# A graph layer's node phase: picks by half tiles of 64 nodes, the output bias as a row, loads in pairs

### Which function is being tuned?

```python
e = edge_attr @ W_e + b_e
m = concatenate([x[dst], x[src], e]) @ W_pre + b_pre      # one row per edge
deg, s1, s2 = segment_sum(1, dst), segment_sum(m, dst), segment_sum(m * m, dst)
mean = s1 / max(deg, 1)
std = sqrt(relu(s2 / max(deg, 1) - mean * mean) + 1e-5)
mx, mn = segment_max(m, dst), segment_min(m, dst)         # 0 where a node has no edge
aggr = concatenate([mean, std, mx, mn])
log_deg, avg_log = log(max(deg, 1) + 1), mean(log(deg + 1))
out = concatenate([x, aggr, aggr * (log_deg / avg_log), aggr * (avg_log / log_deg)])
out = (out @ W_post + b_post) @ W_lin + b_lin
return layernorm(x + out)
```

### What was edited?

- A tile of nodes is halved to 64. A group has 8 windows (`Q`) of 112 rows, one row per partition, in place of 4 windows of 256 rows, two per partition; a window whose count is over 112 sets the flag of the general path. The one-hot block of a group has 8 x 64 columns in place of 8 x 128, and each pick is one product with 64 columns of weights that writes 64 of the 128 partitions.
- The output bias is a 113th row of every window, put there once in the prologue, that every node picks; the bias matmul of the output product is gone.
- SyncE loads indices once for four groups, and edge attributes, x and output once for two. Each such load waits for the later of the groups whose buffers it fills.
- The table of windows in the prologue has 25 x 32 entries in place of 25 x 16, and its counting uses one-hots of blocks of 4 in place of 8. The general path (not taken with these inputs) is adapted.

```diff
-WIN = 2 * P
+HALF = P // 2
+Q = G // HALF
+WIN = 112
-TA, TB = 25, 16
+TA, TB, TC = 25, 32, 4
-LAG_OH, LAG_XS, LAG_Y, LAG_SUM, LAG_NORM, LAG_OUT = (LAG_WIN + 1, LAG_WIN + 2, LAG_WIN + 3, LAG_WIN + 4,
-                                                     LAG_WIN + 5, LAG_WIN + 6)
+LAG_X, LAG_OH, LAG_XS, LAG_Y, LAG_SUM, LAG_NORM, LAG_OUT = (LAG_WIN + 1, LAG_WIN + 1, LAG_WIN + 2, LAG_WIN + 3, LAG_WIN + 4,
+                                                            LAG_WIN + 5, LAG_WIN + 7)
...
                 def load_indices(t):
-                    after(sp, gathered, t.back(SLOTS), 16 * K)
-                    sp.dma_start(idx[t.slot][:, :], dram(src, first_edge(t), [[K, P], [1, K]])).then_inc(idx_in[t.slot], 16)
+                    at = first_edge(t)
+                    after(sp, gathered, t.back(1), 16 * K)
+                    sp.dma_start(idx[:, :, :].rearrange("p s k -> p (s k)"),
+                                 dram(src, at, [[SLOTS * K, P], [1, SLOTS * K]])).then_inc(idx_in, 16)
 
                 def load_edges(t):
                     at = first_edge(t)
-                    after(sp, q_done, t.back(SLOTS))
-                    sp.dma_start(XT[t.slot][F:P, :], dram(attr, at, [[EP, F], [1, G]])).then_inc(attr_in[t.slot], 16)
+                    after(sp, q_done, t.back(SLOTS - 1))
+                    sp.dma_start(XTS[F:P, t.slot:t.slot + 2, :].rearrange("p s e -> p (s e)"),
+                                 dram(attr, at, [[EP, F], [1, 2 * G]])).then_inc(attr_in[t.slot], 16)
...
                     t = i.back(-AHEAD - 1)
                     if t.within(NG):
-                        load_indices(t)
-                        load_edges(t)
+                        if t.slot == 0:
+                            load_indices(t)
+                        if t.slot % 2 == 0:
+                            load_edges(t)
...
-                            lo_row[0:1, 0, bass.ds(t.number * K, K)], engines=[mybir.EngineType.SP],
-                            min_val=0, max_val=EP, skip_runtime_bounds_check_because="clamped on the chip")
+                            lo_row[0:1, 0, bass.ds(t.number * Q, Q)], engines=[mybir.EngineType.SP],
+                            min_val=0, max_val=EP * ROW, skip_runtime_bounds_check_because="clamped on the chip")
                         after(sp, sel_done, t.back(SLOTS))
...
-                        for q in range(K):
-                            sp.dma_start(WINB[t.slot][:, q, :],
-                                         dram(rows_d, los[q] * ROW, [[2 * ROW, P], [1, 2 * ROW]])).then_inc(win_in[t.slot], 16)
-                        after(sp, xn_turned, t.back(SLOTS))
+                        sp.sem_inc(windows_begun, 1)
+                        for q in range(Q):
+                            sp.dma_start(WINB[t.slot][0:WIN, q, :],
+                                         dram(rows_d, los[q], [[ROW, WIN], [1, ROW]])).then_inc(win_in[t.slot], 16)
+                    t = i.back(LAG_X)
+                    if t.within(NG) and t.slot % 2 == 0:
                         n = t.number
-                        if not isinstance(n, int) or n < NG - 1:
-                            sp.dma_start(X4[t.slot][:, :, 0, :], dram(x, n * (G * F), [[F, P], [P * F, K], [1, F]])).then_inc(x_in[t.slot], 32)
+                        at = first_node(t)
+                        after(sp, xn_turned, t.back(SLOTS - 1))
+                        to = shared_x[:, t.slot:t.slot + 2, :].rearrange("p s (k u f) -> p (s k) u f", k=K, u=4)
+                        if not isinstance(n, int) or n < NG - 2:
+                            sp.dma_start(to[:, :, 0, :], dram(x, at, [[F, P], [P * F, 2 * K], [1, F]])).then_inc(x_in[t.slot], 32)
...
                     t = i.back(LAG_OUT)
-                    if t.within(NG):
+                    if t.within(NG) and t.slot % 2 == 0:
                         n = t.number
-                        after(sp, o_done, t)
+                        after(sp, o_done, t.back(-1))
...
                 pool.wait_ge(tiles_made, 1)
-                for b in range(TB):
-                    last = nc.gpsimd.tensor_scalar(oh_b[:, :, b, :], tb_b[:, :].rearrange("p (i c) -> p i c", c=8), float(b), None, ALU.is_equal)
+                for b in range(TB // 2):
+                    last = nc.gpsimd.tensor_scalar(oh_b[:, :, b, :], tb_b[:, :].rearrange("p (i c) -> p i c", c=TC), float(b), None, ALU.is_equal)
...
                     if n == 1:
+                        for b in range(TB // 2, TB):
+                            each(V.tensor_scalar(oh_b[:, :, b, :], tb_b[:, :].rearrange("p (i c) -> p i c", c=TC), float(b), None, ALU.is_equal))
...
-                        after(dve, win_in, t, 16 * K)
+                        after(dve, win_in, t, 16 * Q)
                         after(dve, sel_done, t.back(SLOTS))
-                        V.scalar_tensor_tensor(OH[t.slot].rearrange("p q w n -> p (q w) n"),
-                                               WINB[t.slot].rearrange("p k (w c) -> p (k w) c", w=2)[:, :, KEY_:KEY_ + 1].broadcast_to([P, 2 * K, P]),
-                                               group_base_c[:, bass.ds(j, 1)], node_iota[:, :, :, :].rearrange("p q w n -> p (q w) n"),
+                        V.scalar_tensor_tensor(OH[t.slot], WINB[t.slot][:, :, KEY_:KEY_ + 1].broadcast_to([P, Q, HALF]),
+                                               group_base_c[:, bass.ds(j, 1)], node_iota[:, :, :],
                                                ALU.subtract, ALU.is_equal).then_inc(oh_done, 1)
...
-                        for q in range(K):
-                            for w in range(2):
-                                last = mm(picked[:, q, :], OH[t.slot][:, q, w, :], WINB[t.slot][:, q, w * ROW:w * ROW + PICK],
-                                          start=(q == 0 and w == 0), stop=(q == K - 1 and w == 1))
+                        for q in range(Q):
+                            at = q % 2 * HALF
+                            last = mm(picked[at:at + HALF, q // 2, :], OH[t.slot][:, q, :], WINB[t.slot][:, q, 0:PICK], start=True, stop=True)
                         last.then_inc(sel_done, 1)
                     if n.within(NG):
                         after(pe, xn_copied, n)
                         after(pe, y_added, n.back(1))
-                        mm(pY[:, 0:K * F], ones_b[:, 0:P], bias3[:, 3, :].unsqueeze(1).broadcast_to([3, K, F]), start=True, stop=False)
                         for q in range(K):
                             o = pY[:, q * F:(q + 1) * F]
-                            mm(o, XNT[n.slot][:, 0, q, :], WN1[:, :], start=False, stop=False)
+                            mm(o, XNT[n.slot][:, 0, q, :], WN1[:, :], start=(q == 0), stop=False)
                             last = mm(o, XNT[n.slot][:, 1, q, :], WN2[:, :], start=False, stop=(q == K - 1))
```

More of the change, by code:

```diff
@@ L45 @@
 ROW = KEY_ + 1
-WIN = 2 * P
+HALF = P // 2
+Q = G // HALF
+WIN = 112
+FILL = -7.0
 READY = 3
@@ L189, in build @@
         v0 = sb("v0", [P, F])
[L190 to L197, removed]
+        split_in = sb("split_in", [3, 3, F])
+        split_hi = sb("split_hi", [3, 3, F], bf16)
+        split_r1 = sb("split_r1", [3, 3, F])
+        split_mid = sb("split_mid", [3, 3, F], bf16)
+        split_r2 = sb("split_r2", [3, 3, F])
+        split_lo = sb("split_lo", [3, 3, F], bf16)
+        split_acc = sb("split_acc", [3, 3, F])
+        bias3 = sb("bias3", [3, 3, F], bf16)
         bv = sb("bv", [P, F])
         eps_c = sb("eps_c", [P, 1])
-        idx = slots("idx", [P, K], i32)
+        idx = sb("idx", [P, SLOTS, K], i32)
         dst_i = sb("dst_i", [NG, G + 2], i32)
@@ L217, in build, with carve, carved @@
         tb_b = sb("tb_b", [P, L], bf16)
-        shared = sb("shared", [P, 2 * SLOTS, K * 2 * P])
-        digits = shared[:, :, :].rearrange("p s n -> p (s n)").bitcast(bf16)
+        shared = sb("shared", [P, -(-(TA + TB) * L // 2)])
+        digits = shared[:, :].bitcast(bf16)
         oh_a = digits[:, 0:TA * L].rearrange("p (a l) -> p a l", a=TA)
-        oh_b = digits[:, TA * L:(TA + TB) * L].rearrange("p (i b c) -> p i b c", b=TB, c=8)
+        oh_b = digits[:, TA * L:(TA + TB) * L].rearrange("p (i b c) -> p i b c", b=TB, c=TC)
+        taken = [0]
+        def carve(size):
+            at = taken[0]
+            taken[0] += size
+            return shared[:, at:at + size]
+        def carved(size):
+            return [carve(size) for _ in range(SLOTS)]
         carry_row = sb("carry_row", [1, NG + 1])
@@ L228, in build @@
         avg = sb("avg", [P, 4])
-        m8 = sb("m8", [P, 8])
-        sel16 = sb("sel16", [P, TB])
-        hist = sb("hist", [P, TA, 8])
+        m4 = sb("m4", [P, TC])
+        sel32 = sb("sel32", [P, TB])
+        hist = sb("hist", [P, TA, TC])
         hist_r = sb("hist_r", [P, TA])
@@ L251, in build @@
         EMB = [b[:, :, :].bitcast(bf16) for b in EM]
-        XT = slots("XT", [P, G])
+        XTS = sb("XT", [P, SLOTS, G])
+        XT = [XTS[:, s, :] for s in range(SLOTS)]
```

(101 more changed lines are left out.)

51 lines of the change are left out of this document (28 added, 23 removed).

### What did one profiled run look like?

The page is one execution under the profiler, slowest core; times in us unless marked ns, Lnnn a source line. Parts: engine busy times, 40 slices in busy tenths (PEclk is TensorE's granted clock), DMA queues, the critical chain, the costliest instruction groups (busy, mean ns, idle before and its releaser), DMA issues. The chain is left out here.

```text
span 984.8 us, 24152 instructions
## 1 busy us (share of the span) xinstructions
PE 919.9 (93%) x6482; PEld 806.2 (82%) x6483; DVE 831.1 (84%) x1326; ACT 694.2 (70%) x1669; POOL 461.9 (47%) x421
## 2 busy tenths in 40 slices
PE   2457799999999999999999999999999999999996
PEld 2245588888888888888888888888888888888995
DVE  8787898988988898888889888888988888898663
ACT  0145567787778778777877877787787778777555
POOL 7885554454555445444544544454454455520000
PEclk9779999999999999999999999999999999999998
DMA  2344665666665666566656656665675666564341
GB/s 64 118 108 109 178 169 153 162 177 154 154 174 163 155 159 176 154 153 173 163 156 159 176 156 155 170 165 159 154 177 159 150 171 167 157 150 96 86 102 32
DMA packets 262155, 145.53 MB, mean 148 GB/s; under 512 B 186400, under 2 KB 236832, under 8 KB 262117
## 3 DMA queue, kind: packets, MB, share of 16 engines
q1 hardware_dynamic: 249572, 132.21, 49.9%
q0 software_dynamic: 12544, 12.87, 7.3%
HBM read 118.07 MB, written 26.92 MB: 147 GB/s over the span
## 5 line engine op out<-in xcount | busy, mean ns | idle before, releaser
L474 POOL DMA_INDIRECT XA<-in_x,idx x392 | 440.0, 1122 | 410.3 <-DMA idx<-in_src 315.1
L855 PE MATMUL pT<-RM,MM 128*128 128x192 f32 x784 | 194.8, 331 | 4.1 <-DVE Z L755 4.1
L856 PE MATMUL pT<-RF,MU 128*128 128x192 f32 x784 | 193.7, 329 | 0.0
L882 PE MATMUL pP<-win_all,shared 128*128 128x67 f32 x1568 | 186.1, 272 | 0.0
L855 PEld LDWEIGHTS pT<-RM,MM 128*128 128x128 f32 x784 | 142.3, 193 | 51.8 <-issue 51.8
L882 PEld LDWEIGHTS pP<-win_all,shared 128*128 128x128 f32 x1568 | 182.8, 192 | 0.0
L739 DVE TENSOR_TENSOR_SCAN MM<-EM,MM,pQ 128x512 f32<-128x512 bf16 x98 | 125.4, 1280 | 67.1 <-PE pT L858 60.5
L891 PE MATMUL pY<-WN,shared 128*128 128x64 f32 x784 | 156.6, 281 | 0.0
L892 PE MATMUL pY<-WN,shared 128*128 128x64 f32 x784 | 152.0, 276 | 0.0
L918 ACT ACTIVATE YSQ<-Y 128x256 f32<-128x256 f32 x98 | 40.8, 417 | 152.6 <-issue 116.2
L856 PEld LDWEIGHTS pT<-RF,MU 128*128 128x128 f32 x784 | 140.1, 192 | 0.0
(11 more groups left out here) (208 smaller groups left out, 1154.4 us busy)
## 6 DMA issues: line engine op xcount, KB each, us to landing
EM<-mask_scratch SPq DMA_DIRECT2D x98, 512.0 KB
win_all<-row_scratch SPq DMA_DIRECT2D x392, 68.0 KB
row_scratch<-R SPq DMA_DIRECT2D x98, 136.0 KB, 3.0
XT<-in_edge_attr SPq DMA_DIRECT2D x98, 128.0 KB, 2.6
shared_x<-in_x SPq DMA_DIRECT2D x97, 128.0 KB
out<-O SPq DMA_DIRECT2D x97, 128.0 KB
XA<-in_x,idx POOLq DMA_INDIRECT x392
idx<-in_src SPq DMA_DIRECT2D x98, 2.0 KB, 2.6
```

What stands on the lines that cost most here:

```text
L474: pool.indirect_dma_start(out=XA[t.slot][:, k, :], out_offset=None, in_=x[:, :], in_offset=bass.IndirectOffsetOnAxis(ap=idx[t.slot][:, k:k ...
L855: mm(o, MM[t.slot][:, at], RM[:, :, :].rearrange("p a b -> p (a b)"), start=(k % (K // 2) == 0), stop=False)
L856: mm(o, MU[t.slot][:, at], RF[:, :, :].rearrange("p a b -> p (a b)"), start=False, stop=False)
L882: last = mm(picked[:, q, :], OH[t.slot][:, q, w, :], WINB[t.slot][:, q, w * ROW:w * ROW + PICK], start=(q == 0 and w == 0), stop=(q == K - ...
```

### What were the times without the change?

| what | value |
|---|---|
| time, median of 3 runs | 988.24 us |
| the profiled execution's own time | 986.58 us |
| its span | 984.8 us |
| TensorE (PE) busy | 919.9 us, 93% |
| VectorE (DVE) busy | 831.1 us, 84% |
| ScalarE (ACT) busy | 694.2 us, 70% |
| GpSimd (POOL) busy | 461.9 us, 47% |
| DMA | 262,155 packets, 145.53 MB, 148 GB/s |

### What happened to the run time?

The kernel now needs 27.0% more time.

The changed kernel takes 1252.65 us (median of 4 runs, 1249.38 to 1256.54) against 986.50 us for the kernel before (median of 4, the three of the table above among them): a ratio of 1.270 (95% interval 1.266 to 1.273). The forecast was 1065 us with 1000 to 1100 as its range. The direction and the place were right, the size was not.

What follows compares the result with a forecast made beforehand. TensorE, never idle at 9.07 us a group, would yield to SyncE's late windows: about 10 us a group, +83 us over 89 groups, plus 5 in the prologue, less 8 in the tail; 1065 us predicted, 1000 to 1100.

Steps and rivals of the forecast that it cites:

- The direction: Whole kernel: slower, at a chance of 0.76, against 0.19 for faster and 0.05 for same.
- the landing of the windows: SyncE's window loads: eight issues of 0.5 us, landing 2.6 us after the last begins, 8.6 us after the pQ product's end.
- the late release: SyncE's order: every second step the paired edge load waits for the next step's pQ product, holding windows back; +83 us.
- the way from there to the next release: VectorE, then TensorE, after windows land: one group 7.4, one-hot, reciprocal and scan 2.5, releasing product 1.1 us; to T+19.6.
- the forecast's 20: Time of a pair of groups between releases: T+19.6, some 20 us; about 10 us a group in place of 9.07.
- the forecast's 89 groups: The groups with windows, over which about 10 us a group in place of 9.07 was to add 83 us.
- two small terms: Prologue and tail: more one-hots in the prologue add 5 us, the ungated tail gives back 8 us.
- the picks: TensorE's 16 passes, 1.90 us a group: half the columns of weights were estimated to save 0.4 to 0.9 us.
- what the change would be worth without the late windows: Rival: if windows land by T+5, TensorE sets the pace at 8.2 us a group, about 915 us; faster had 0.19.

### Why was the forecast right in kind and wrong in size?

**The main cause.** Loading edge attributes for two groups at once means waiting for the later of the two buffers: it is released by TensorE's product into `pQ` (which reads the edge attributes) of the next pipeline step, not of the same one. The window loads stand behind that wait in SyncE's order (they went out 2.4 us after the edge load, 614.71 against 612.29), and VectorE's one-hot of that very next step needs them. The one-hot therefore waits 6.4 to 8.6 us in every second step between 400 and 800 us (8.28 us in the pair read here), and the product that will release the next edge load comes after it. With nothing changed but the place of the paired edge load, from the start of SyncE's step to its end, the whole change took 986.3 us in place of 1252.7; the old kernel with the paired edge load alone, at the start of the step, took 1203.5 us. Neither half tiles nor short rows, the bias row nor indices for four groups cost such time: all of them were in the 986.3 us.

**Right: the place and the landing of the windows.** The forecast put the loss at the late release, and had the windows land 8.6 us after the releasing product ends. Measured: one-hot start at 620.06, product end at 612.11, 7.95 us. Each of the eight issues takes 0.49 us (3.94 / 8), as reckoned; the 2.6 us from the last issue to its landing had been taken from the edge load and were 1.8 for a window.

**Wrong: the way from there to the next release.** The forecast was 1065 us, from 20 us a pair of groups. The step that failed is "Then VectorE has one whole group (7.4) and a one-hot, reciprocal and scan (2.5) to do before TensorE may start the product that releases the next pair, 1.1", 11.0 us. It followed one engine. From the one-hot, the chain goes on through VectorE only up to the sum of Y (626.11), 6.1 us; then it passes to ScalarE, whose next instruction in the program is the square of that sum and which has stood idle for 4.57 us before it: from the square of Y (626.61) to the copy of the turned x, further down the same step (end 631.83), 5.2 us; then the output product needs that copy and stands ahead of the pQ product in TensorE's order: 631.88 to the end of pQ at 634.80, 2.9 us. That is 14.7 us in place of 11.0 in this pair and, with half the clock on the last stretch, 17.0 in the one before (one-hot at 595.15, end of pQ at 612.11). Counted by the mean pair of 23.93 us, the forecast's 20 was 4 us short. A group then costs 2.90 us more than before (11.96 - 9.06), and over the forecast's 89 groups that is 258 of the 266 us. Its two small terms, 5 us more in the prologue and 8 us back in the tail, were not tested.

**Not in the forecast: the clock.** TensorE, which never paused before, had gaps of about 2 us, and after them ran at the 1.2 GHz level for several us (granted clock 0.50 from 608 to 614 us): the releasing pQ product took 2.02 us in place of 1.08 in nine of 16 pairs. Extra products that nobody reads, put into the gap ahead of the output product (and ahead of the other pQ product of the pair), made it fast in all pairs and brought the whole change from 1252.7 to 1210.9 us. Filling other gaps raised the mean clock from 0.825 to 0.902 and left a pair at 23.9 us, with ten of 17 releasing products still slow: the clock of the instructions on the chain counted, not the mean. In the whole change as it is, pairs that end at a fast releasing product took 22.5 to 23.2 us. So of the 4 us that the forecast was short, about 1 is the clock (an estimate from these pairs; 23.9 to 23.0 us in the run with the filled gap), and about 3 the path through ScalarE and the output product.

**Mis-sized, and without effect here: the picks.** Half the columns of weights were to save 0.4 to 0.9 us of the 1.90 us a group; the 16 passes take 0.69 us, 1.21 less (604.23 us, at a granted clock of 1.00). The Trainium skill, page "TensorEngine Tiling (Array Packing)", section "Tiling Modes", states that different tiles can load weights and multiply in parallel. The trace agrees with it: the products alternate between the two halves of the output partitions, and a pass costs 0.043 us (0.69 / 16) in place of 0.119. No run tells the parallel halves apart from the halved columns of weights.

**Wrong as well: what the change would be worth without the late windows.** The forecast had TensorE at 8.0 to 8.4 us a group then, and about 915 us. That did not come: with the edge loads single again the kernel took 973.8 us, 8.72 us a group. TensorE was busy for 7.9 us of that (677 of 750 us), 1.2 less than before, but 0.83 us are now a wait for ScalarE's copy of the turned x. Before, the picks covered it: the copy ended at 509.64 us and the picks at 510.42. VectorE, with a shorter one-hot, waits longer for ScalarE's root, 0.82 us a group in place of 0.46. SyncE, with eight window issues a group, has next to no slack left (between 400 and 800 us it waits 0.8 us for the product into `pQ`, with four window loads 89.1); with four window loads for the same bytes 946.9 us were reached, and a group still took 8.61 us, with TensorE and VectorE waiting for ScalarE. That these waits are the next limit is argued and not tested.

### What carries over to other kernels?

Before two loads are merged, look up which event releases the merged one, and what stands behind it in the issuing engine's order: a later release holds back every load behind it, so a load with a late release belongs at the end of the step (here 986.3 us at its end, 1252.7 at its start). When a wait moves a pipeline off its pace, follow the loop back to its own release across all engines, each in its program order, rather than adding up the busy time of one; and read the granted clock of the instructions on that loop, not the mean.

### What did the runs show of the hardware that was not expected?

- Narrow products gained more than the columns they shed: with 64 columns of weights in place of 128, alternating between the halves of the array, 16 passes of 67 columns went from 1.90 to 0.69 us, a factor of 2.75. Which of the two did how much is open.
- With the same bytes and rows of 272 bytes, eight window loads a group of 29.8 KB showed a higher DMA busy share between 150 and 900 us than four of twice the size: 0.71 against 0.64, at 160 and 161 GB/s, with 294,044 packets in all against 287,770. Why is open.
- The mean granted clock says little about time: from 0.825 to 0.902 a pair of groups did not change (23.9 us); with the releasing product at full clock in all pairs it went to 23.0 us.
